# Level 1 of a four-level decoder: from one group of eight sequences at a time to a pipeline over visits of four sequences, with six extra products per visit

**Profiler page.** One profiled execution on the slowest core, in us unless ns is written; L12 is line 12 of the kernel. 1 busy time (PEld: TensorE's weight loads), 2 busy tenths in 40 slices (PEclk: granted clock), 3 DMA queues, 4 the chain that ended last, 5 costly groups with the idle time before them and its releaser, 6 DMA issues.

```text
span 4873.9 us, 95405 instructions
## 1 busy us (share of the span) xinstructions
PE 4327.6 (89%) x36517; PEld 2509.4 (51%) x36517; DVE 2404.2 (49%) x6528; ACT 2320.0 (48%) x7413; POOL 533.9 (11%) x623
## 2 busy tenths in 40 slices
PE   7888998989989989998899888998899888998896
PEld 4444774454454454456554454454554454454592
DVE  5555225546546546545463555436563555436423
ACT  4566434444444444442354546445554546445342
POOL 0111430001001001005210001100020001100150
PEclk9999999999999999999899999999999999999897
DMA  5000550000000000005300000000000000000172
GB/s 202 12 11 11 153 153 16 14 8 26 14 8 26 14 8 16 9 3 173 96 15 14 10 6 10 24 14 1 6 25 15 10 6 10 10 2 1 57 228 74
DMA packets 107774, 183.75 MB, mean 38 GB/s; under 512 B 13344, under 2 KB 69408, under 8 KB 107200
## 3 DMA queue, kind: packets, MB, share of 16 engines
q1 hardware_dynamic: 92544, 147.51, 10.2%
q0 software_dynamic: 13632, 28.04, 1.6%
q10 hardware_dynamic: 1152, 2.10, 0.1%
HBM read 126.36 MB, written 51.23 MB: 36 GB/s over the span
## 4 chain that ended last, share of the span: by engine, by line
PE 68%; DVE 16%; ACT 9%; issue 4%; DMA 2%; POOL 1%; SPq 0%; DVEq 0%; ACTq 0%; POOLq 0%
PE bank L727 6%; PE bank L886 6%; PE bank L760 4%; PE bank L1225 3%; PE bank L903 3%; PE bank L1325 3%; PE bank L748 3%; PE bank L1336 3%; PE bank L1207 3%; PE bank L807 3%; PE bank L734 3%; PE bank L1040 3%; DVE rowmax L2030 3%; PE bank L1024 3%; PE bank L872 2%
## 5 line engine op out<-in xcount | busy, mean ns | idle before, releaser
L1567 ACT ACTIVATE work<-bank,rowmax 128x128 f32<-128x128 f32 x2048 | 717.5, 390 | 203.1 <-DVE rowmax L2030 203.1
L727 PE MATMUL bank<-mask_causal,identb 128*128 128x512 bf16 x2103 | 569.2, 394 | 27.6 <-DVE qd L1872 8.7
L1567 ACT ACTIVATION_READ_ACCUMULATOR work<-bank,rowmax 128x1 f32 x2048 | 471.8, 230 | 0.0
L2030 DVE TENSOR_REDUCE rowmax<-bank 128x4 f32<-128x512 f32 (+1 forms) x640 | 348.7, 578 | 235.7 <-PE bank L886 232.3
L1910 DVE TENSOR_REDUCE rowmax<-bank 128x4 f32<-128x308 f32 (+1 forms) x512 | 275.4, 579 | 309.2 <-PE bank L1029 164.9
L903 PE MATMUL bank<-ident,work 128*128 128x128 f32 x2048 | 316.3, 283 | 88.4 <-DVE probsT L2096 79.7
L1501 ACT ACTIVATE probsT<-bank 77x512 f32<-77x512 f32 (+1 forms) x512 | 276.6, 591 | 238.7 <-PE bank L1059 238.7
L727 PEld LDWEIGHTS bank<-mask_causal,identb 128*128 128x128 bf16 x2103 | 200.6, 101 | 272.2 <-issue 97.5
L1441 ACT ACTIVATE part<-bank,eps 128x512 f32<-128x512 f32 x232 | 157.7, 680 | 375.3 <-PE bank L760 374.8
L903 PEld LDWEIGHTS bank<-ident,work 128*128 128x128 f32 x2048 | 239.3, 143 | 186.3 <-DVE probsT L2096 124.1
L886 PE MATMUL bank<-km,q 32*128 32x512 f32 (+1 forms) x1280 | 308.7, 558 | 0.0
(11 more groups left out here) (357 smaller groups left out, 7897.2 us busy)
## 6 DMA issues: line engine op xcount, KB each, us to landing
slot<-in_w_L_ffn SPq DMA_DIRECT2D x78, 578.0 KB
slot<-in_w_stream SPq DMA_DIRECT2D x41, 512.0 KB
expert_rows<-slot SPq DMA_DIRECT2D x36, 516.0 KB, 6.7
slot<-in_w_L_ffn SPq DMA_DIRECT2D x39, 450.0 KB
qd<-expert_rows SPq DMA_DIRECT2D x117, 129.0 KB
back<-pair_rows SPq DMA_DIRECT2D x24, 512.0 KB, 5.3
slot<-in_w_stream SPq DMA_DIRECT2D x16, 256.0 KB
pair_rows<-qd,dest POOLq DMA_INDIRECT x234
```

The lines of the kernel that those rows point to most:

```text
L727: nc.tensor.matmul(b[:], identb[:], mask["causal"][:].unsqueeze(1).to_broadcast([P, 4, P]), start=True, stop=True)
L1567: ins = nc.scalar.activation(out, raw, ACT.Exp, bias=top, accum_out=expsum[t % 2][:, 4 * r + j:4 * r + j + 1])
L2030: V.tensor_reduce(m[:, 4 * r:4 * r + J], banks.where(("scores", n, c, s, r))[:, 0:J * nk] .rearrange("p (j k) -> p j k", j=J), AX_X, ALU.m ...
```

**Starting point.**

| | before |
|---|---|
| median of three runs | 4884.39 us |
| the profiled execution | 4876.34 us, span 4873.9 us |
| PE busy | 4327.6 us (89%) |
| DVE, ACT, POOL busy | 2404.2 (49%), 2320.0 (48%), 533.9 us (11%) |
| mean granted clock of TensorE | 0.963 |
| PE in the chain that ended last | 68% (DVE 16%, ACT 9%) |

**Reference program.**

```python
x = _layernorm(x + _L0_ffn_ref(x, ...), axis=-1)
...
x = _layernorm(x + _L1_attn_ref(x, ...), axis=-1)
x = _layernorm(x + _L1_xattn_ref(x, ctx_512, ...), axis=-1)
...
def _L1_attn_ref(x, Wq, Wk, Wv, Wo, bo, ln1_g, ln1_b, W1, b1, W2, b2, ln2_g, ln2_b):
    ...
    def causal_linear_attn(q, k, v):
        q = softmax(q, axis=-1)
        k = elu(k) + 1.0
        ...      # bucket u reads the sums of k v and k over the buckets before it
    def self_attention(x, Wq, Wk, Wv, Wo, bo):
        q, k, v = (mh(x @ Wq), mh(x @ Wk), mh(x @ Wv))
        lo = local_attn(q[:, :4], k[:, :4], v[:, :4])
        go = causal_linear_attn(q[:, 4:], k[:, 4:], v[:, 4:])
        return concatenate([lo, go]) @ Wo + bo
    for i in range(4):
        x = x + self_attention(layer_norm(x, ln1_g[i], ln1_b[i]), Wq[i], Wk[i], Wv[i], Wo[i], bo[i])
        h = layer_norm(x, ln2_g[i], ln2_b[i])
        x = x + (gelu(h @ W1[i] + b1[i]) @ W2[i] + b2[i])
    return x
```

**Modification.** A visit is one chain of four sequences in one layer, and an item is one sequence of it. `VISITS` orders all 32 visits so that four chains (two groups) pass layer 0, then layer 1, and so on; then come the other two groups. A tick handles one item in each stage, four ticks a visit. The layer's other work hangs on ticks counted from a visit's first item: the first norm at -6 and -5, queries and keys at -4, linear features at -3, values at -2, the linear heads at -1, the output product at 6, the second norm at 7, the MLP's up at 8 and down at 9. On TensorE the ticks with remainder 2 by four have six extra products of 128 x 128 by 128 x 512 in bfloat16, which nothing reads; ticks at the two ends of the whole run have six as well. All four groups are combined and normalized before the pipeline, and cross-attention follows it, group by group. The columns of `Wo`, `W2` and their biases are centred once, during level 0, and written to DRAM, so the layers' norms need no centring product. Attention scores have two banks, and everything outside the items shares four. Every visit loads ScalarE's Gelu table and the common one again.

```diff
-            piece(f"L1_{i}", g, [("proj", (tagged(f"L1_{i}", g), c)) for c in range(CHAINS)])
-            piece(f"L1_{i}_mlp", g, [("proj", (tagged(f"L1_{i}_mlp", g), c)) for c in range(CHAINS)])
+            for part in (f"L1_{i}", f"L1_{i}_mlp"):
+                piece(part, g, [("proj", (tagged(part, h), c)) for h in (g, g + 1) for c in range(CHAINS)])
     blocks_of("L1_ffn", True)
     for g in range(GROUPS):
         for a in ("L2_a1", "L2_a2"):
...
-            e = norm(n + "_ln1", y, e, "hn", g=n + "_ln1", centred=i == 0)
-            e = mha(n, "hn", e, y, "y", D=16, mask="causal", linear=True, bo=n + "_bo")
-            e = norm(n + "_ln2", "y", e, "hn", g=n + "_ln2")
...
@@ -277,6 +276,27 @@
 
 
 SEQ = whole()
+
+LANES = 2 * CHAINS
+VISITS = [(LANES // CHAINS * turn + lane // CHAINS, lane % CHAINS, i)
+          for turn in range(GROUPS * CHAINS // LANES) for i in range(DEPTH) for lane in range(LANES)]
+
...
+FIRST_TICK, LAST_TICK = -6, PER * (len(VISITS) - 1) + 13
...
-                             "head": (4, 5), "first": (0, 1, 2), "second": (3, 4, 5)})
+                             "head": (4, 5), "first": (0, 1, 2), "second": (3, 4, 5),
+                             "item_scores": (0, 1), "item_turned": (2,), "item_out": (3,), "layer": (4, 5, 6, 7)})
 
...
@@ -486,6 +508,7 @@
         lcol = [sb(f"lcol{c}", [P, 4 * PER * 4]) for c in C]
         gtmp = [sb(f"gtmp{c}", [P, 8, PER, EXPERTS]) for c in C]
         gcol = [sb(f"gcol{c}", [P, 8, PER]) for c in C]
...
+        for g in range(GROUPS):
+            for c in C:
+                stream_of[g, c] = back[c][:].rearrange("p i s d -> p (i s d)")[:, 0:TOK] if g % 2 else B["y"][c][:]
...
@@ -1378,6 +1420,165 @@
                         nc.tensor.matmul(b[:, 0:TOK], tern[:], B[st["src"]][c][:], start=True,
                                          stop=True).then_inc(*made("proj", (st["name"], c)))
 
+                def layers(st, second, then):
+                    drain(second)
+
+                    def scores(n, c, s):
+                        if s == 0:
+                            pe.wait_ge(*have("q", (n, c)))
+                            pe.wait_ge(*have("k_masked_s", (n, c, 0)))
+                            pe.wait_ge(*have("k_masked_v", (n, c, 1)))
+                        for r in range(2):
+                            b = bank(("scores", n, c, s, r), ("probs", (n, c, s, r)), "item_scores")
+                            nc.tensor.matmul(b[:, 0:2 * P], identb[:], mask["causal"][:].unsqueeze(1).to_broadcast([P, 2, P]),
+                                             start=True, stop=False)
+                        for r in range(2):
+                            g32 = slice(32 * r, 32 * r + 32)
+                            nc.tensor.matmul(banks.where(("scores", n, c, s, r))[:, 0:2 * P], B["q"][c][g32, s * P:(s + 1) * P],
+                                             km[c][g32, s, 0:2, :], start=False, stop=True
+                                             ).then_inc(*made("scores", (n, c, s, r)))
+
+                    def turn(t, n, c, s):
+                        b = bank(("turned", n, c, s), ("turned_v", (n, c, s)), "item_turned")
+                        for r in range(2):
+                            pe.wait_ge(*have("probs", (n, c, s, r)))
+                            for j in range(2):
+                                ins = nc.tensor.transpose(b[:, (2 * r + j) * P:(2 * r + j + 1) * P], item_probs[t % 2][:, r, j, :],
+                                                          ident[:])
+                        ins.then_inc(*made("turned", (n, c, s)))
+
+                    def turn_spread(t, n, c, s):
+                        b = bank(("wide_turned", n, c, s), ("wide_taken", (n, c, s)), "layer")
+                        pe.wait_ge(*have("wide", (n, c, s)))
+                        nc.tensor.transpose(b[0:64, 0:P], spread[t % 2][:, 0, 0:64], ident[:]
+                                            ).then_inc(*made("wide_turned", (n, c, s)))
+
...
+                    def output(g, c, i):
+                        n = tagged(f"L1_{i}", g)
+                        b = bank(("proj", n, c), ("residual", (n, c)), "layer")
+                        pe.wait_ge(*have("context", (n, c, PER - 1)))
+                        nc.tensor.matmul(b[:, 0:TOK], layer_weight(i, g, "Wo"), B["oL1"][c][:], start=True, stop=True
+                                         ).then_inc(*made("proj", (n, c)))
+
+                    def variance_of(name, c):
+                        b = bank(("variance", name, c), ("log_var", (name, c)), "layer")
+                        pe.wait_ge(*have("squared", (name, c)))
+                        nc.tensor.matmul(b[:, 0:TOK], average[:], B["sq"][c][:], start=True, stop=True
+                                         ).then_inc(*made("variance", (name, c)))
+
+                    def queries_and_keys(g, c, i):
+                        n = tagged(f"L1_{i}", g)
+                        if g % 2 == 0 and c == 0:
+                            arrived(n)
+                        pe.wait_ge(*have("normed", (tagged(f"L1_{i}_ln1", g), c)))
+                        for a in "qk":
+                            b = bank((a + "_raw", n, c), ("q", (n, c)) if a == "q" else ("k_masked_s", (n, c, 0)), "layer")
+                            nc.tensor.matmul(b[0:64, 0:TOK], layer_weight(i, g, "W" + a), B["hn"][c][:], start=True, stop=True
...
+                    def up(g, c, i):
+                        n = tagged(f"L1_{i}_mlp", g)
+                        if g % 2 == 0 and c == 0:
+                            arrived(n)
+                        pe.wait_ge(*have("normed", (tagged(f"L1_{i}_ln2", g), c)))
+                        for m in range(4):
+                            b = bank(("hid_raw", n, c, m), ("hid", (n, c, m)), "layer")
+                            nc.tensor.matmul(b[:, 0:TOK], layer_weight(i, g, "W1")[:, m * P:(m + 1) * P], B["u"][c][:],
+                                             start=True, stop=True).then_inc(*made("hid_raw", (n, c, m)))
+
+                    def down(g, c, i):
+                        n = tagged(f"L1_{i}_mlp", g)
+                        b = bank(("proj", n, c), ("acc_taken" if i == DEPTH - 1 else "residual", (n, c)), "layer")
+                        for m in range(4):
+                            pe.wait_ge(*have("hid", (n, c, m)))
+                            ins = nc.tensor.matmul(b[:, 0:TOK], layer_weight(i, g, "W2")[:, m * P:(m + 1) * P], hid[c][:, m, :],
+                                                   start=(m == 0), stop=(m == 3))
+                        ins.then_inc(*made("proj", (n, c)))
...
+                    for t in range(FIRST_TICK, LAST_TICK + 1):
+                        quiet = t < 0 or t >= PER * len(VISITS) + 2
+                        if visit_due(t, 6):
+                            output(*visit_due(t, 6))
...
+                        if visit_item(t):
+                            scores(*visit_item(t))
+                        if visit_item(t - 2):
+                            turn_spread(t - 2, *visit_item(t - 2))
+                            attend(t - 2, *visit_item(t - 2))
+                        if visit_due(t, -5):
+                            g, c, i = visit_due(t, -5)
+                            variance_of(tagged(f"L1_{i}_ln1", g), c)
+                        if visit_due(t, 7):
+                            g, c, i = visit_due(t, 7)
+                            variance_of(tagged(f"L1_{i}_ln2", g), c)
+                        if visit_item(t - 1):
+                            turn(t - 1, *visit_item(t - 1))
+                        if visit_due(t, -4):
+                            queries_and_keys(*visit_due(t, -4))
+                        if visit_due(t, 8):
+                            up(*visit_due(t, 8))
+                        if visit_due(t, 9):
+                            down(*visit_due(t, 9))
+                        if visit_due(t, -3):
+                            global_features(*visit_due(t, -3))
+                        if visit_due(t, -2):
+                            values(*visit_due(t, -2))
+                        if visit_due(t, -1):
+                            global_heads(*visit_due(t, -1))
+                        if visit_due(t, 13) and visit_due(t, 13)[2] == DEPTH - 1:
+                            g, c, i = visit_due(t, 13)
+                            variance_of(tagged("L1_attn_ln", g), c)
+                        if quiet:
+                            warm(6, "item_scores")
+                        elif t % PER == 2:
+                            warm(6, "layer")
+                    step(then)
+                    step(then)
+
                 heads = dict(mha=mha_head, xattn=xattn_head, route=route_head)
...
+                    def soften(t, n, c, s):
+                        for r in range(2):
+                            act.wait_ge(*have("row_max", (n, c, s, r)))
+                            if r == 0 and visit_item(t - 2):
```

(138 more changed lines are left out.)

246 lines of the change are left out of this document (235 added, 11 removed).

**After the run.** New time over old: 0.9545, so faster.

The change makes the kernel faster. The median is 4661.52 us (nine runs, 4641.04 to 4674.19) against 4877.78 us (ten runs), a ratio of 0.9545 with a 95% interval of 0.9523 to 0.9567.

What follows compares the result with a forecast made beforehand. TensorE was taken to bound level 1's layers: a visit falls from 35.1 to 26.8 us, saving 266 us; 35 and 25 us given back leave net 206 us, so 4680 us, between 4630 and 4785.

Steps and rivals of the forecast that it cites:

- The forecast of the time: Whole kernel: 4680 us, net saving 206 us, with a chance of 0.92 of faster by over 0.5%.
- That TensorE bounds the layers, and that the pipeline frees it of unread products, centring and idle: Level 1's layers: TensorE is the bound; a visit falls from 35.1 to 26.8 us, saving 266 us over 32.
- The work of a visit: TensorE in level 1: 33.4 us busy less 8.2 unread and 2.3 centring, plus 1.6 for new dummies, 24.5 us.
- The waits: Pipeline ticks: uneven, gelus with both table loads in one tick, scores waiting for exponentials; 2.3 us a visit.
- The six products: TensorE in the pipeline: six new dummies at 0.26 us each add 1.6 us a visit.
- What is given back in level 1: Level 1: about 18 filling and draining ticks, 35 us; combine and norm of four groups in a row, 25 us.
- That the other levels keep their time: Levels other than level 1: their time stays unchanged.
- The way to the other side: Pipeline: every tick a 9 us round trip PE, DVE, ACT, PE; visit 36 us, kernel 4973 us; slower: chance 0.05.

**Why the prediction was right.**

The main cause of the measured outcome is that TensorE bounds level 1's layers, and that the pipeline, with work of four chains at hand, needs less time on it that isn't work: a chain's layer takes 26.35 us where it took 35.0, which over 32 of them is 277 us. Some 70 us came back elsewhere, and the spans differ by 207.9 us.

**The forecast of the time.** 4680 us was forecast and 4661.52 measured; the saving was forecast as 206 us and measured as 216 by the medians. That the number is so close is in part luck: the mechanism was right, but errors in its terms cancelled twice, as told below.

**That TensorE bounds the layers, and that the pipeline frees it of unread products, centring and idle.** Right. Each chain's layer has the same 138 matmul records before and after, unread products and centring left out, and they take 24.4 us. Of the 35.1 us before (the layer of a group from 783.93 to 854.11 us, halved), 6.4 us were unread products (59 for two chains, at 0.217 each) and 1.7 us centring (two products of 0.86 us a chain). The remaining 2.6 us are waits, 2.0 of them shown as idle. After, 1.3 us of unread products and 0.65 us of waits are left.

It was not the centring. With the centred weights alone, in the old order of work, the kernel took 4925.14 us, 1.1% more than before, and a layer of a group 71.0 us in place of 70.0. And the pipeline with twelve unread products a visit, whose extra 1.3 us are most of the time of the centring products, still took 4682.94 us.

Nor can it be the unread products alone. The old order without them wasn't tried, but the profile's chain of work that ended last bounds what it could give, since what is left on that chain still has to be done in turn. In the layer from 783.93 us, 7.4 of the 12.8 us of unread products lie on it, 3.7 us for each of the two chains of sequences. At least 5.0 of the 8.75 us saved needed more than that. Whether it would have given anything is open: the chain of the changed kernel holds its six unread products too, 1.29 us a visit, and leaving them out gave nothing.

**The work of a visit, forecast as 22.9 us plus 1.6 us for the six products, 24.5 in all.** Too small: it is 24.4 + 1.3 = 25.7 us, shown with TensorE busy 200.00 of 200 us when VectorE took up queries and keys earlier. 10.5 us were taken off the busy time of 33.4 us for unread products and centring, and they took 8.1; the busy time itself was 0.9 us more than the work that it stood for. The unread products were taken off at 0.26 us each, their share of the group's busy time; from one start to the next six take 1.30 us, 0.217 each, while one is recorded with 0.379. Records of pipelined products overlap, so durations overstate what taking one away frees. The Trainium skill, "TensorE: Matmul & The Clock Gate", section "Wait — 56ns, not 53.3ns?", gives a start-to-start of 215.7 ns for 512 columns at the full clock; this trace agrees.

**The waits, forecast as 2.3 us a visit.** Too large: they are 0.65 us. The two errors nearly cancel, 26.8 forecast against 26.35. The kind of wait was named rightly, an uneven tick with the other engines in turn, but its place wasn't the gelus: it is a circuit (a chain of waits that comes back to its start one visit later) through VectorE, ScalarE and TensorE whose link in the heaviest tick is the bank of the keys. Without the six products a visit stayed at 26.37 us; with VectorE's queries and keys then moved ahead of the context copies and turned probabilities it fell to 25.2 us and the kernel to 4608.06 us.

**The six products, forecast as a cost of 1.6 us a visit.** Wrong: they cost nothing here. Without them the kernel took 4654.48 us (ratio to before 0.954, with them 0.9545) and the visit was the same. Two circuits happen to have the same length: one through the six products, one around them. Twelve products lengthen the first, and a visit takes 27.5 us, 0.5 more than TensorE's own 27.0. They bring nothing either: the clock was 1.00 in the pipeline with none, six and twelve. Once the part that both circuits share is shorter, they cost: 25.7 us a visit with them and 25.2 without.

**What is given back in level 1: forecast 35 us for filling and draining and 25 us for combining four groups in a row.** 47 us were given back, but not there. The pipeline does fill and drain in 33 us (876 against 843), and combining four groups in a row takes about 56 us (713.47 to 769.44). But the kernel before filled and drained in each of its four groups, which the forecast left out. Combining, filling and draining together took 100 us before and 88 after. What lost the 47 us is cross-attention with routing, which the forecast took as unchanged: 282 us before and 329 after, at a lower granted clock. So level 1 gave back 36 us net where 60 were forecast; level 0 with its 17 us, and the spread of one execution, made up the difference. That is luck.

**That the other levels keep their time.** Wrong by 17 us in level 0. VectorE waited 7.21 us in the first group for the weights that it centres, and the first long run of unread products starts at 24.65 in place of 20.71 us, behind the means of the biases that are centred too. With the centring one group later the first routing products started at 144.2 in place of 155.6 us; the kernel's median, 4649.48 us, isn't clear of the noise. In levels 2 and 3 the profiled execution was 18.2 us longer, with the same counts of instructions; in the traces of the six variants the same stage took 2222 to 2245 us, on both sides of before's 2229, so 18 us lie within the spread of single executions, and no effect of the change is shown.

**The way to the other side**, a tick of 9 us by a round trip PE, DVE, ACT, PE. It didn't come: such a trip exists, but at 26.35 us for four ticks it is 6.6 us a tick, just above TensorE's own 6.4.

**What to carry to other kernels.**

Before taking products or waits out of a stage, ask whether the engine's own work or a circuit through several engines paces it: leave out work that nothing reads, and if the period stays to the tenth of a microsecond, it is a circuit. Such work may lie on the chain that ended last and still cost nothing, where a second circuit of the same length goes around it. Then follow the chain of waits once round; a reordering of 1.1 us on an engine that is busy 69% can be worth more than all the products taken from the one that is busy 99%. Count what removing a pipelined product frees from one start to the next, not by its recorded duration. And count filling and draining in the kernel before too.

**What the runs showed of the hardware.**

Cross-attention ran at a lower clock when its four groups followed each other. Windows of two groups before, in their old places, and of all four after, each from the group's first product to the last transpose of its routing:

```profile
1385.31:1454.08 68.77, 61.28 (x1055) 42.32 (x1053) 25.87 (x72) 32.17 (x78) 0.30 (x2) 1.00 0.01 2
2124.83:2198.80 73.97, 66.88 (x1068) 45.83 (x1067) 28.73 (x88) 32.18 (x78) 0.31 (x2) 0.90 0.02 4
```

```profile
1644.96:1713.83 68.87, 62.13 (x1052) 43.19 (x1051) 25.55 (x72) 30.97 (x76) 0.31 (x2) 0.97 0.02 4
1715.75:1794.53 78.78, 69.58 (x1080) 47.91 (x1079) 30.48 (x114) 31.17 (x78) 16.56 (x24) 0.87 0.06 18
1796.15:1884.16 88.01, 79.62 (x1080) 55.06 (x1079) 30.48 (x114) 31.17 (x78) 16.57 (x24) 0.75 0.05 16
1886.08:1974.02 87.94, 79.72 (x1095) 56.27 (x1093) 33.26 (x131) 31.16 (x78) 16.57 (x24) 0.75 0.05 16
```

The last three after have small products of the group before's routing in them as well. Their length goes with the clock. With nearly the same instructions the second to fourth group took 77 us at 0.90, 79 at 0.87, 82 at 0.81 and 88 at 0.75 in the traces of the changed kernel and its five variants, and the first one 67 us at 1.00. The four lengths add up to 302 to 330 us there, so two of these kernels can differ by 28 us for no reason in their layers. Carried on in a straight line to 1.00, a group is at about 70 us, so the lower clock costs about 46 us after and 8 before: an estimate of 38 of the 47 us that cross-attention lost. In the third group it stood at its lower level in one piece:

```profile
1799.00:1835.80 36.80, 33.28 (x597) 23.33 (x599) 18.94 (x75) 17.34 (x46) 0.00 (x0) 1.00 0.03 6
1836.00:1873.00 37.00, 35.67 (x451) 26.10 (x444) 8.20 (x33) 9.91 (x25) 16.27 (x22) 0.50 0.10 31
```

TensorE was 90% busy before the clock fell. In the second and the third group it fell within about 1 us of the first small products of the routing before (1753.53 and 1834.75 us), which follow an idle time of 1.3 us. Before the change those products stand between a layer's, and the clock stays at 1.00 there (1135 us). Why it falls wasn't tried.

ScalarE's table loads show 1.28 us each and no more: in the trace without the six products one starts at 1091.92 and the gelus at 1093.22 us. The Trainium skill, "ScalarE: Activation LUTs", section "What ACT_TABLE_LOAD costs", gives 1283 ns for the load, which agrees, and a drain of about 1380 ns on top of it, of which nothing is seen here.
